# Cross attention on one core: the small buffers declared behind the large ones

## The chip, the cores and the metric

One core of a Trainium2 chip runs the whole program. The metric is the device time of one execution in microseconds (us). TensorE (PE in the profile; its weight loads are PEld) does the matmuls, VectorE (DVE), ScalarE (ACT) and GpSimd (POOL) the rest; SyncE (SP) issues the transfers.

## The reference

For each of 32 sequences, x and y are [256 channels, 1024 positions] in float32, and the four weights are shared:

```python
x_q = jnp.einsum('oc,bcn->bno', w_qk, y)
x_k = jnp.einsum('oc,bcn->bon', w_qk, x)
x_v = jnp.einsum('oc,bcn->bon', w_v, x) + b_v[None, :, None]
energy = jnp.einsum('bnc,bcm->bnm', x_q, x_k)
attention = jax.nn.softmax(energy, axis=-1)
attention = attention / (1e-07 + attention.sum(axis=1, keepdims=True))
x_r = jnp.einsum('bcn,bnm->bcm', x_v, attention)
x_r = jax.nn.relu(jnp.einsum('oc,bcn->bon', w_t, x - x_r) + b_t[None, :, None])
return x + x_r
```

## The kernel before

All buffers stay for the whole run; there are no pools. Each call of `sb` takes the next free bytes of a partition, in the order of the calls, in multiples of 32 bytes. Every engine's program is written out in order, with semaphores; nothing is scheduled by a planner.

To keep float32 precision with the type float32r, an operand is split into a high and a low part, and a product is three matmuls: high with high, high with low, low with high. A matmul has two operands in SBUF: the stationary one, 128 columns (512 bytes of a partition) that a weight load brings into the array, and the moving one, 512 or 256 columns (2048 or 1024 bytes) that streams past. The weight load of the next matmul runs while the present one streams. PE's work for one sequence is, in this order (names as the prediction uses them):

- **G** (`g_block`, L644, 24 matmuls): for the next sequence, w_qk^T w_qk (`g_hi`, `g_lo`) against x, 512 columns.
- **PV** (`pv_pass`, L685): stationary `z_hi`/`z_lo`, moving the attention rows `p_hi`/`p_lo`, 512 columns; 24 matmuls behind G, 96 in a sequence.
- the column sums (`add_quadrants`, L692), for which DVE then makes the inverse (`col_inverse`) and scales PV's result (`scale`).
- **Z** (`z_half`, L653, 2 x 24 matmuls): stationary x, moving `hnT` (the weights w_v and w_t joined), 256 columns. ACT (`z_high`) and DVE (`z_low`) then split the result; `z_low` stands behind `scale` on DVE.
- the products (`product`, L593, 84 in a sequence): the energies, in seven products p1 to p7 of a Strassen-like scheme, for each of four pairs of row blocks; stationary y (`y_hi`, `y_lo`), moving `gx_hi`/`gx_lo`. p1 of the first pair waits for `z_low` of half 0, p5 for that of half 1. p6 waits for the copy of p1's result by ACT (`copy_b`, L291, to `ev`).
- **W** (`w_half`, `w_block`, L661, 4 quarters of 6 matmuls) between the products of the first pair: stationary `wtT`, moving the previous sequence's x, 512 columns.

The order in the first pair is p1, W, p6, p5, W, p7, p3, p2, p4, W, W, and then the second pair follows with p1, p5, p2, p6. On DVE `energy_out` (L431) adds parts of the energies and takes the row maxima when p2 and p4 are done; ACT then runs the exponentials (L300) of both rows, `p_high` (L308) of the first, and only then `copy_b` of the second pair.

In the program as built, `g_hi` begins at byte 16512 of a partition. Its place and that of others, as bytes past the last multiple of 2 KB, is:

| buffers | before | after the change |
|---|---|---|
| g, hnT, wtT | 128 | 128 |
| x, y_raw, y, gx, ev, z, p, colsum, turn_buf | 1824 | 128 |
| res | 256 | 128 |
| same_row, zeros | 288, 800 | 288, 800 |

A stationary operand is a block of 512 bytes of such a buffer, so it begins at this place plus 0, 512, 1024 or 1536; a moving operand of 512 columns begins at this place itself, `hnT`'s at this place or 1024 further.

Of the kernel before, what the change touches and what calls it, by code (L numbers as in the profile page):

```python
# [10 lines left out]
P = 128  # L11
# [24 lines left out]
def xattn_kernel(nc: bass.Bass, x: bass.AP, y: bass.AP, w_qk: bass.AP, w_v: bass.AP, b_v: bass.AP,  # L36
                 w_t_T: bass.AP, b_t: bass.AP, out: bass.AP):
    B, C, N = x.shape
    KT = C // P
# [12 lines left out]
    with ctx:  # L52
        def sb(name, shape, dt=FP32):
            return ctx.enter_context(nc.sbuf_tensor(name, shape, dt))
# [4 lines left out]
        g_hi, g_lo = sb("g_hi", [P, KT, C], FP32R), sb("g_lo", [P, KT, C], FP32R)  # L59
        hnT_hi, hnT_lo = sb("hnT_hi", [P, KT, C], FP32R), sb("hnT_lo", [P, KT, C], FP32R)  # L60
        wtT_hi, wtT_lo = sb("wtT_hi", [P, KT, C], FP32R), sb("wtT_lo", [P, KT, C], FP32R)
        bv_sb, bt_sb = sb("bv_sb", [P, KT]), sb("bt_sb", [P, KT])
        eps_wb, bias, neg_bias = sb("eps_wb", [P, KT]), sb("bias", [P, KT]), sb("neg_bias", [P, KT])
        same_row = sb("same_row", [P, P])
        zeros = sb("zeros", [P, C])

        x_sb = [sb(f"x_sb{i}", [P, KT, N]) for i in range(2)]
        x_hi = [sb(f"x_hi{i}", [P, KT, N], FP32R) for i in range(2)]
# [13 lines left out]
        colsum = sb("colsum", [P, N])  # L82

        turn_buf = sb("turn_buf", [P, N])
        s_part, s_eps, s_inv = (sb(name, [P, N // Q]) for name in ("s_part", "s_eps", "s_inv"))
        neg_max, row_sum, row_inv = (sb(name, [P, NT]) for name in ("neg_max", "row_sum", "row_inv"))
        res = sb("res", [P, KT, N])

        wqk_sb = res[:, 0, 0:KT * C].rearrange("p (k c) -> p k c", k=KT)
        wv_sb = res[:, 0, KT * C:2 * KT * C].rearrange("p (k c) -> p k c", k=KT)  # L90
# [738 lines left out]
```

## Time and profile before

| | |
|---|---|
| median of 3 runs | 1884.51 us (1882.46 to 1885.28) |
| profiled execution | 1884.3 us, span 1882.5 us |
| granted clock of TensorE, mean | 0.999 of full |
| PE, PEld busy | 1875.4, 1571.5 us |
| DVE, ACT, POOL busy | 1464.6, 1299.8, 781.4 us |
| moved to and from HBM | 101.46 MB, 54 GB/s |

The span is that of the profiled execution between its first and last instruction; the 1.8 us to its own time lie outside it. PE's busy time is a union of matmul records that overlap, each from its start to a modelled end, so how far apart matmuls start says more than how long a record is. One sequence takes about 58 us, and all but the first and last look alike.

### The profile page before, as it was taken

Reading aid. Unit: us, or ns where it says so; the run is one execution under the profiler, and the core shown is the slowest. Engines: PE = TensorE matmul, PEld = TensorE weight load, DVE = VectorE, ACT = ScalarE, POOL = GpSimd, SP = SyncE. Lnnn points to the kernel's source line nnn. Section 1 sums busy time; section 2 is a strip of 40 time slices with the busy share of each in tenths; the row PEclk is TensorE's granted clock in tenths of the full one; section 3 lists DMA queues with packets and bytes.
Section 4 is the critical chain, followed back from the end, with each engine's and each line's share of the span. In section 5 each row is a group of like instructions: output and inputs, shape, how many; then the busy total and the mean of one; then the engine's idle time right before and its main releaser. Section 6 shows DMA issues by size and latency. Waiting matters only on the chain.

```text
span 1882.5 us, 26348 instructions
## 1 busy us (share of the span) xinstructions
PE 1875.4 (100%) x8948; PEld 1571.5 (83%) x8948; DVE 1464.6 (78%) x1843; ACT 1299.8 (69%) x1793; POOL 781.4 (42%) x420
## 2 busy tenths in 40 slices
PE   9999999999999999999999999999999999999999
PEld 7888888888888888888888888888888888888887
DVE  6888777787777877778777788777787777877777
ACT  6677666677666776667766677666677666776664
POOL 5552444533444324444244452444533444324430
PEclk9999999999999999999999999999999999999999
DMA  3111111011110111111111111111011110111100
GB/s 106 52 39 46 68 67 67 22 49 62 67 67 28 62 45 67 67 45 45 45 67 67 51 38 45 67 67 67 22 50 61 67 67 29 60 45 67 68 12 34
DMA packets 33946, 101.93 MB, mean 54 GB/s; under 512 B 4208, under 2 KB 4976, under 8 KB 33904
## 3 DMA queue, kind: packets, MB, share of 16 engines
q1 hardware_dynamic: 33360, 101.46, 15.0%
q8 instruction: 14, 0.23, 0.0%
q14 instruction: 28, 0.23, 0.0%
q10 hardware_dynamic: 544, 0.00, 0.0%
HBM read 67.90 MB, written 33.55 MB: 54 GB/s over the span
## 4 chain that ended last, share of the span: by engine, by line
PE 99%; ACT 1%; DVE 0%; issue 0%; DVEq 0%
PE pv L685 37%; PE row_b L593 18%; PE row_a L593 14%; PE pv L661 10%; PE row_b L653 5%; PE row_a L653 5%; PE row_b L644 5%; PE row_a L644 5%; PE row_a L692 0%; PE pv L767 0%; PE pv L653 0%; ACT p_sb L300 0%; ACT p_hi L308 0%; PE pv L775 0%; PE row_b L803 0%; DVE colsum L449 0%
## 5 line engine op out<-in xcount | busy, mean ns | idle before, releaser
L198 POOL TENSOR_TENSOR y_lo<-y_raw,y_hi 128x896 fp32r<-128x896 f32 x128 | 279.4, 2206 | 582.3 <-ACT y_hi L262 393.1
L456 DVE SCALAR_TENSOR_TENSOR p_lo<-p_sb,row_inv,p_hi 128x1024 fp32r<-128x1024 f32 x256 | 328.3, 1283 | 94.4 <-ACT p_hi L308 94.4
L291 ACT ACTIVATE ev<-row_b 128x512 f32<-128x512 f32 x384 | 228.4, 595 | 198.4 <-PE row_b L593 198.3
L183 POOL TENSOR_TENSOR x_lo<-x_sb,x_hi 128x1024 fp32r<-128x1024 f32 x63 | 152.5, 2422 | 444.8 <-ACT x_hi L250 444.8
L300 ACT ACTIVATE p_sb<-p_sb,neg_max 128x1024 f32<-128x1024 f32 x256 | 295.0, 1153 | 46.3 <-DVE neg_max L431 42.2
L308 ACT ACTIVATE p_hi<-p_sb,row_inv 128x1024 fp32r<-128x1024 f32 x256 | 292.4, 1142 | 33.4 <-PE pv L685 30.8
L449 DVE SCALAR_TENSOR_TENSOR colsum<-p_sb,row_inv,colsum 128x1024 f32<-128x1024 f32 x224 | 290.3, 1296 | 8.7 <-DVE row_inv L439 0.8
L685 PE MATMUL pv<-p_hi,z_hi 128*128 128x512 f32 x1024 | 274.8, 390 | 0.0
L685 PE MATMUL pv<-p_hi,z_lo 128*128 128x512 f32 x1024 | 273.8, 389 | 0.0
L685 PE MATMUL pv<-p_lo,z_hi 128*128 128x512 f32 x1024 | 273.8, 389 | 0.0
L685 PEld LDWEIGHTS pv<-p_hi,z_hi 128*128 128x128 f32 x1024 | 192.2, 188 | 40.9
L685 PEld LDWEIGHTS pv<-p_hi,z_lo 128*128 128x128 f32 x1024 | 192.2, 188 | 40.3
L685 PEld LDWEIGHTS pv<-p_lo,z_hi 128*128 128x128 f32 x1024 | 192.1, 188 | 40.0 <-DVE p_lo L456 0.2
L431 DVE CUSTOM_DVE_ANT_0 p_sb<-row_a,ev 128x1024 f32<-128x1024 f32 x128 | 156.5, 1223 | 70.1 <-PE row_a L593 70.1
L593 PE MATMUL row_b<-gx_hi,y_hi 128*128 128x512 f32 x512 | 201.5, 394 | 2.4 <-DVE gx_lo L391 1.3
L593 PE MATMUL row_b<-gx_lo,y_hi 128*128 128x512 f32 x512 | 199.9, 390 | 0.0
L593 PE MATMUL row_b<-gx_hi,y_lo 128*128 128x512 f32 x512 | 199.8, 390 | 0.0
L431 DVE CUSTOM_DVE_ANT_0 p_sb<-row_b,ev 128x1024 f32<-128x1024 f32 x128 | 156.5, 1223 | 10.9 <-PE row_b L593 10.8
L208 POOL TENSOR_TENSOR gx_lo<-ev,gx_hi 128x1024 fp32r<-128x1024 f32 x63 | 150.0, 2406 | 1.3 <-ACT gx_hi L280 1.3
L593 PE MATMUL row_a<-gx_hi,y_hi 128*128 128x512 f32 x384 | 150.2, 391 | 0.2 <-ACT ev L295 0.2
L593 PE MATMUL row_a<-gx_lo,y_hi 128*128 128x512 f32 x384 | 150.1, 391 | 0.0
L593 PE MATMUL row_a<-gx_hi,y_lo 128*128 128x512 f32 x384 | 150.0, 391 | 0.0
(129 smaller groups left out, 3581.2 us busy)
## 6 DMA issues: line engine op xcount, KB each, us to landing
x_sb<-x SPq DMA_DIRECT2D x64, 512.0 KB, 3.8
out<-res SPq DMA_DIRECT2D x62, 512.0 KB, 2.9
y_raw<-y SPq DMA_DIRECT2D x64, 256.0 KB, 3.6
y_raw<-y SPq DMA_DIRECT2D x32, 512.0 KB, 3.6
out<-res SPq DMA_DIRECT2D x4, 256.0 KB, 2.0
res<-w_qk SPq DMA_DIRECT2D x1, 256.0 KB, 3.6
res<-w_t_T SPq DMA_DIRECT2D x1, 256.0 KB, 7.1
res<-w_v SPq DMA_DIRECT2D x1, 256.0 KB, 7.2
```

The source lines that it names most:

```text
L198: nc.gpsimd.tensor_tensor(y_lo[:, :, cols], y_raw[:, 1:8, cols], y_hi[:, :, cols].bitcast(FP32), ALU.subtract).then_inc(y_lo_done, 1)
L291: nc.scalar.activation(ev[:, to, :], bank_b, ACT.Copy, scale=scale).then_inc(b_copied, 1)
L300: nc.scalar.activation(p_sb[r][:, :], p_sb[r][:, :], ACT.Exp, scale=-1.0, bias=neg_max[:, j:j + 1], accum_out=row_sum[:, j:j + 1]).then_in ...
L308: nc.scalar.activation(p_hi[r][:, :], p_sb[r][:, :], ACT.Copy, scale=row_inv[:, j:j + 1]).then_inc(p_hi_done, 1)
L431: nc.vector.tensor_tensor_reduce(out=p_sb[r][:, :], in0=(row_a, row_b)[r][:, :], in1=ev[:, 2 * r:2 * r + 2, :].rearrange("p k n -> p (k n) ...
L449: nc.vector.scalar_tensor_tensor(out=colsum[:, :], in0=p_sb[r][:, :], scalar=inv, in1=colsum[:, :], op0=ALU.mult, op1=ALU.add).then_inc(ac ...
L456: nc.vector.scalar_tensor_tensor(out=p_lo[r][:, :], in0=p_sb[r][:, :], scalar=row_inv[:, j:j + 1], in1=p_hi[r][:, :].bitcast(FP32), op0=AL ...
L593: last = nc.tensor.matmul(dst, a[:, ya, rows_of(t)], g[:, gb, :], start=start and n == 0, stop=n == 2, skip_group_check=not start)
L644: last = nc.tensor.matmul(dst, g[:, kt, rows_of(half)], v[par][:, kt, cols_of(h)], start=(kt == 0 and n == 0), stop=(kt == KT - 1 and n == 2))
L653: last = nc.tensor.matmul(dst[:, i * C:(i + 1) * C], v[par][:, kt, rows_of(h * NP + i)], w[:, kt, :], start=(kt == 0 and n == 0), stop=(kt ...
L661: last = nc.tensor.matmul(pv[:, mt, cols_of(h)], w[:, kt, rows_of(mt)], v[par][:, kt, cols_of(h)], start=False, stop=(kt == KT - 1 and n = ...
L685: last = nc.tensor.matmul(pv[:, mt, cols_of(h)], z[:, j, rows_of(mt)], p[r][:, cols_of(h)], start=(t + r + n == 0), stop=(t == NP - 1 and ...
```

## The change

The declarations of the five bias buffers, of `same_row` and of `zeros` move from behind the weights to the end, and `res` moves ahead of the small statistics. Nothing else is edited. The instructions of every engine are the same ones in the same order, and only their SBUF addresses differ, as in the table above.

```diff
--- before.py
+++ after.py
@@ -59,10 +59,6 @@
         g_hi, g_lo = sb("g_hi", [P, KT, C], FP32R), sb("g_lo", [P, KT, C], FP32R)
         hnT_hi, hnT_lo = sb("hnT_hi", [P, KT, C], FP32R), sb("hnT_lo", [P, KT, C], FP32R)
         wtT_hi, wtT_lo = sb("wtT_hi", [P, KT, C], FP32R), sb("wtT_lo", [P, KT, C], FP32R)
-        bv_sb, bt_sb = sb("bv_sb", [P, KT]), sb("bt_sb", [P, KT])
-        eps_wb, bias, neg_bias = sb("eps_wb", [P, KT]), sb("bias", [P, KT]), sb("neg_bias", [P, KT])
-        same_row = sb("same_row", [P, P])
-        zeros = sb("zeros", [P, C])
 
         x_sb = [sb(f"x_sb{i}", [P, KT, N]) for i in range(2)]
         x_hi = [sb(f"x_hi{i}", [P, KT, N], FP32R) for i in range(2)]
@@ -82,9 +78,14 @@
         colsum = sb("colsum", [P, N])
 
         turn_buf = sb("turn_buf", [P, N])
+        res = sb("res", [P, KT, N])
+
+        bv_sb, bt_sb = sb("bv_sb", [P, KT]), sb("bt_sb", [P, KT])
+        eps_wb, bias, neg_bias = sb("eps_wb", [P, KT]), sb("bias", [P, KT]), sb("neg_bias", [P, KT])
+        same_row = sb("same_row", [P, P])
+        zeros = sb("zeros", [P, C])
         s_part, s_eps, s_inv = (sb(name, [P, N // Q]) for name in ("s_part", "s_eps", "s_inv"))
         neg_max, row_sum, row_inv = (sb(name, [P, NT]) for name in ("neg_max", "row_sum", "row_inv"))
-        res = sb("res", [P, KT, N])
 
         wqk_sb = res[:, 0, 0:KT * C].rearrange("p (k c) -> p k c", k=KT)
         wv_sb = res[:, 0, KT * C:2 * KT * C].rearrange("p (k c) -> p k c", k=KT)
```

## Rows read from the trace of the kernel before

**Rows 1.** The page: span, busy time, clock in 40 slices, chain by engine.
```profile
span 1882.5 us, 26348 instructions
...
PE 1875.4 (100%) x8948; PEld 1571.5 (83%) x8948; DVE 1464.6 (78%) x1843; ACT 1299.8 (69%) x1793; POOL 781.4 (42%) x420
...
PEclk9999999999999999999999999999999999999999
...
PE 99%; ACT 1%; DVE 0%; issue 0%; DVEq 0%
```

**Rows 2.** Chain that ended last, 524 to 583 us: start us, us, what.
```profile
524.24 4.54 PE pv L685 x20
528.78 2.81 PE row_b L644 x12
...
534.39 5.46 PE pv L685 x24
...
542.95 2.88 PE row_a L653 x24
...
546.55 1.40 PE pv L661 x6
...
553.45 2.81 PE pv L661 x12
...
558.30 0.69 PE row_b L593 x3
```

**Rows 3.** Groups on PE, shapes apart: busy us, mean ns of one, idle before.
```profile
L685 PE MATMUL pv<-p_hi,z_hi 128*128 128x512 f32 x1024 | 274.8, 390 | 0.0
...
L661 PE MATMUL pv<-x_hi,wtT_hi 128*128 128x512 f32 x256 | 101.6, 397 | 0.0
...
L775 PE MATMUL pv<-zeros 128*128 128x256 f32 x10 | 2.3, 379 | 0.0
...
L792 PE MATMUL pv<-res 128*128 128x256 f32 x8 | 1.9, 379 | 0.0
```

**Rows 4.** Timeline of PE: start us, us, instructions, 520 to 550 us.
```profile
534.23 1.09 PE L685 MATMUL pv<-p_hi,z_hi 128*128 128x512 f32 x4
535.16 1.07 PE L685 MATMUL pv<-p_hi,z_lo 128*128 128x512 f32 x4
...
548.48 0.39 PE L593 MATMUL row_a<-gx_hi,y_hi 128*128 128x512 f32 x1
```

**Rows 5.** Timeline of DVE, 520 to 560 us, idle time and its releaser last.
```profile
540.04 0.19 DVE L470 TENSOR_SCALAR s_eps<-row_a 128x32 f32<-128x32 f32 x1 [2.57 <-PE row_a L692]
...
544.32 1.22 DVE L416 TENSOR_TENSOR z_lo<-row_b,z_hi 128x1024 fp32r<-128x1024 f32 x1
546.92 1.23 DVE L416 TENSOR_TENSOR z_lo<-row_a,z_hi 128x1024 fp32r<-128x1024 f32 x1 [1.39 <-ACT z_hi L286]
...
552.80 1.23 DVE L431 CUSTOM_DVE_ANT_0 p_sb<-row_a,ev 128x1024 f32<-128x1024 f32 x1 [0.76 <-PE row_a L593]
```

**Rows 6.** Timeline of the weight loads, 545 to 546.5 us.
```profile
545.43 0.19 PEld L653 LDWEIGHTS row_a<-hnT_hi,x_lo 128*128 128x128 f32 x1
545.59 0.19 PEld L593 LDWEIGHTS row_b<-gx_hi,y_hi 128*128 128x128 f32 x1
```

**Rows 7.** Timeline of PE, 545.6 to 562 us.
```profile
552.38 0.39 PE L593 MATMUL row_a<-gx_hi,y_lo 128*128 128x512 f32 x1
```

**Rows 8.** Timeline of ACT, 550 to 560 us.
```profile
554.07 1.15 ACT L300 ACTIVATE p_sb<-p_sb,neg_max 128x1024 f32<-128x1024 f32 x1 [0.99 <-DVE neg_max L431]
...
557.41 0.57 ACT L291 ACTIVATE ev<-row_b 128x512 f32<-128x512 f32 x1
```

**Rows 9.** Timeline of the weight loads, 557 to 559.5 us.
```profile
557.69 0.19 PEld L593 LDWEIGHTS row_a<-gx_hi,y_lo 128*128 128x128 f32 x1
558.03 0.19 PEld L593 LDWEIGHTS row_b<-gx_hi,y_hi 128*128 128x128 f32 x1
```

**Rows 10.** Waits, whole span: us in total, times, longest us.
```profile
PEld row_b L593 <- ACT ev L291: 5.9, 28, 1.6
```

## The prediction

> **What bounds the kernel now.** First the page: PE is busy 1875.4 us of a span of 1882.5, and the chain that ended last is PE for 99% [rows 1]. So the time is the sum of the paces at which matmuls follow each other, plus the few places where a weight load comes late. The change moves no instruction, only addresses. So the question is whether a matmul's pace in this trace depends on where its two operands lie. The chain's pieces tell: in one sequence's 58 us, length by count is the pace [rows 2].
>
> - PV matmuls (L685, z against p, both 1824 bytes past a multiple of 2 KB): 20 in 4.54 us, 227 ns each.
> - G matmuls (L644, g at 128, x at 1824): 12 in 2.81 us, 234 ns each.
> - W matmuls (L661, wtT at 128, x at 1824): 6 in 1.40 and 12 in 2.81 us, again 234 ns.
> - Z matmuls (L653, x at 1824 against hnT at 128, only 256 columns wide): 24 in 2.88 us, 120 ns.
>
> The groups by shape repeat it over the run: a PV matmul is recorded with 390 ns, a W matmul of the same shape with 397 [rows 3]. Same shape, same type, a granted clock of 9 in every slice [rows 1], and 7 ns apart; what differs is the pair of addresses. A second sign says that it is a matter of falling into step: the first four PV matmuls behind the G block start at 534.23 and the next four at 535.16 [rows 4]. That is 0.93 us for four, 232 ns each, although their addresses are PV's; all 24 take 5.46 us [rows 2], so the other 20 take 4.53, 226.5 each. I use 226.7 as the pace in step. Operands that begin at the same place find this step and stay in it; those of G and W never do. Why the step exists no row says.
>
> A rule speaks against all this. The Trainium skill, "TensorE: Matmul & The Clock Gate", section "Step-by-step: what each phase is for", has weight loads and moving operand on two independent read ports, so that loading the next weights takes nothing from the running matmul; by it the change is worth 0 us. The trace does not agree as it stands: 227 against 234 ns for one shape [rows 2].
>
> **The change part by part.** All operands of these four kinds then begin 128 bytes past a multiple of 2 KB. Their weights start at that plus a multiple of 512 bytes, in PV and products as in G, W and Z; so the pairs of G and W come to stand as those of PV and the products (L593) stand today. I take 226.7 ns for them.
>
> *G.* 24 matmuls, two pieces like that of 2.81, take 5.62 us and become 24 x 0.2267 = 5.44: 0.18 us. The PV matmuls behind it no longer have to fall into step: 5.46 - 5.44 = 0.02. Nothing else paces this stretch: p_hi, p_lo and the last maxima were made before, and no wait of PE is recorded here. 0.20 us per sequence.
>
> *W, first two quarters* (2 x 6 among the first products): 2 x (1.40 - 1.36) = 0.08 us. The products between them are out of step today too, but the first few behind Z will still be, so I count nothing for them. One wait comes close: p5 (548.48, its weights one pace earlier, 548.25 [rows 4]) needs z_lo, which DVE ends at 546.92 + 1.23 = 548.15 [rows 5]. PE arrives some 0.06 us sooner; 0.10 us are there.
>
> *W, last two quarters* (12 in one piece): 2.81 - 2.72 = 0.09 us, and these I count as lost. Behind them PE comes to p6 of the second pair, whose weight load waits for ACT's copy. From PE's last row_a matmul (552.38 [rows 7]) DVE takes the maxima (552.80, idle before until that matmul [rows 5]), ACT works without a pause from 554.07 to the end of the copy at 557.41 + 0.57 = 557.98 [rows 8], and the load goes at 558.03 instead of 557.69 + 0.23 = 557.92 [rows 9]. It is 0.11 us late already, and the list of waits has it 28 times [rows 10]. Today the piece there shows only 0.69 for 0.68 us [rows 2], so the slack of a load under its predecessor is just used up. PE 0.09 sooner means 0.09 more waiting, since the chain starts from PE itself.
>
> *Z.* Its pace in the new place no row shows. Below, at the same 120 ns, nothing changes. Were it faster, nothing would be gained: DVE starts at 540.04 on PE's column sums (idle 2.57 before), works on to z_lo at 544.32 + 1.22 = 545.54 [rows 5], and the load of the next product goes at 545.59, 0.04 us after its turn (545.43 + 0.12) [rows 6]. DVE's chain, not Z, sets that moment. Were Z slower, the first 0.04 us would be hidden. So the near end is 0. The far end is a Z worse by what separates W from PV, 7 ns: 48 x 7 = 0.34 - 0.04 = 0.30 us per sequence. I take no change, since the nearest row is Z's own, and W's 7 ns are those of a 512-column shape. By the Trainium skill, "TensorE: Matmul & The Clock Gate", section "Back-to-back issue gap", a warm matmul follows the last after its columns over 2.4 plus 2.5 ns, an estimate of 216 ns for PV and 109 for Z; PV in step and Z today would both stand 11 ns above it, which would leave Z where it is, and no row here shows that gap itself.
>
> *PV and products* keep their relation and change only the absolute place (1824 to 128). I take 0. The nearest rows: fp32 matmuls on zeros (800 past 2 KB) and on the weights in res (256 past) are recorded with the same 379 ns [rows 3]. DVE, ACT, POOL and the DMAs wait for PE more than it waits for them; a change of theirs would show only in the two chains above, and I take 0.
>
> *Sum.* 31 sequences x (0.20 + 0.08) = 8.7 us. At the start, 24 matmuls of G (L781, L786): 24 x 7 ns = 0.17. At the end, 24 of W: 0.17. Together 9.0 us. The profiled execution took 1884.3 us (span 1882.5 and 1.8 around it), 0.2 under the median of the runs shown: 1884.3 - 9.0 = 1875.3 us.
>
> **Rivals.**
>
> *The address does nothing*, and G and W are slow for another reason, such as weights from small tensors low in memory: 1884.3 us. For it, place and tensor go together in this trace. Against it, PV itself runs at 232 ns until it is in step. 8%. The skill's rule of two independent read ports, above, ends at the same time.
>
> *Z worsens* by the 7 ns above: 31 x 0.30 = 9.3 us back, 1884.6 us. For it, Z's stream is half as long, so what suits 512 columns need not suit it. Against it, 120 ns are what it has while out of place. 6%; with smaller losses of Z, or another late load that eats W's first quarters (31 x 0.08 = 2.5 us, 1877.8), 15% more, still under 1880.7.
>
> *p6's wait does not take the 0.09 us*, and the products gain too: 31 x 0.09 = 2.8 us more, about 1872 us. 15%.
>
> *PV and products lose their step* (the other side): what holds them could be the absolute place. They are 3 x 1024 + 32 x 84 = 5760 matmuls; at G's pace each costs 7 ns more, 40 us, 1884.3 + 40 = 1925 us (G and W then gain nothing). It decides from 9.0 us / 5760 = 1.6 ns per matmul upward. Only the fp32 rows speak against it. 5%.
>
> *They speed up too*: the shortest full-width records, those of the fp32 matmuls, have 379 ns, 11 under PV's 390 [rows 3]. If PV and products came down to that, it would be up to 5760 x 11 ns = 63 us, less what ACT's and DVE's chains then hold back: 1812 to 1868 us. Against it, nothing in the trace ties those 11 ns to a place. 4%.
>
> **How the numbers follow.** Forecast 1875.3 us, with 47% for it within 1.5 us. A measurement of this kernel tells about 0.2% (3.8 us) from no change, so faster means under 1880.7. To faster count the forecast 47, the small losses 15, the missing wait 15 and the speed-up 4: 81%. Same: the useless address 8 and most of Z's full loss, 5: 13%. Slower: the lost step 5, a Z beyond its bound 1: 6%. The range goes from 1868 (W's last quarters, the products and the edges gained) to 1882 (a good part of Z's loss) and leaves out some 2 in 10, at the useless address, the lost step and the speed-up.
>
> **What would show it.** Right: pieces of 12 G or W matmuls last 2.72 us, the PV piece after G 5.44, p6's load waits 0.09 us more (its line in the list of waits grows from 5.9 to about 8.5 us), PV stays at 226.7. If Z becomes faster, the load before the first product waits for DVE by as much. Wrong: G and W still at 234, or a Z piece longer than 2.92 us, or PV's pieces of 20 longer than 4.54.

## The result and the profile after

| | median | runs | against before |
|---|---|---|---|
| before | 1884.47 us | 6 (1882.46 to 1885.28) | |
| after | 1876.06 us | 6 (1875.25 to 1876.65) | 0.9957 (95%: 0.9946 to 0.9967) |

The change takes 8.4 us; 9.0 were forecast. The profiled execution took 1876.65 us. The page of the changed kernel, as in [rows 1]:

```profile
span 1874.8 us, 26348 instructions
...
PE 1867.6 (100%) x8948; PEld 1571.5 (84%) x8948; DVE 1462.5 (78%) x1843; ACT 1299.7 (69%) x1793; POOL 781.7 (42%) x420
...
PEclk9999999999999999999999999999999999999999
...
PE 99%; ACT 1%; DVE 0%; issue 0%; DVEq 0%
```

The span is 7.7 us shorter and PE is still the chain. The chain's pieces in one sequence of the changed kernel (start us, us, what; lines are one higher than before), against [rows 2]:

```profile
522.71 4.53 PE pv L686 x20
527.25 2.72 PE row_b L645 x12
...
532.68 5.45 PE pv L686 x24
...
541.23 2.88 PE row_a L654 x24
...
544.83 1.38 PE pv L662 x6
...
547.57 1.36 PE pv L662 x6
...
551.65 2.72 PE pv L662 x12
...
556.41 0.79 PE row_b L594 x3
```

G now takes 2.72 us for 12 matmuls (2.81 before), the last two quarters of W the same 2.72, PV behind G 5.45 (5.46), Z 2.88 as before. PV's 20 take 4.53. Only W's first quarter, behind Z, is still partly out of step (1.38). The last piece, p6 of the second pair, has grown from 0.69 to 0.79 us. Its weight loads, against [rows 9]:

```profile
555.80 0.19 PEld L594 LDWEIGHTS row_a<-gx_hi,y_lo 128*128 128x128 f32 x1
556.24 0.19 PEld L594 LDWEIGHTS row_b<-gx_hi,y_hi 128*128 128x128 f32 x1 [0.25 <-ACT ev L292]
```

The load goes at 556.24 where 555.80 + 0.23 = 556.03 was its turn, so it is 0.21 us late instead of 0.11, and the row names ACT's copy. Over the span, as in [rows 10]:

```profile
PEld row_b L594 <- ACT ev L292: 10.1, 33, 1.6
```

The load of the first product behind Z stands as in [rows 5, 6]; first the changed kernel's z_low from DVE's timeline, then the weight loads at the end of Z from PE's (start us, us):

```profile
538.31 0.19 DVE L471 TENSOR_SCALAR s_eps<-row_a 128x32 f32<-128x32 f32 x1 [2.37 <-PE row_a L693]
...
542.60 1.21 DVE L417 TENSOR_TENSOR z_lo<-row_b,z_hi 128x1024 fp32r<-128x1024 f32 x1
```

```profile
543.71 0.19 PEld L654 LDWEIGHTS row_a<-hnT_hi,x_lo 128*128 128x128 f32 x1
543.87 0.19 PEld L594 LDWEIGHTS row_b<-gx_hi,y_hi 128*128 128x128 f32 x1
```

DVE ends z_low at 542.60 + 1.21 = 543.81, and the load follows at 543.87, 0.04 us after its turn.

Averaged over the 30 whole sequences of each trace, from start to start of matmuls, a sequence takes 58.13 us before and 57.87 after. Its parts in ns:

| part | matmuls | before | after | change |
|---|---|---|---|---|
| G | 24 | 5613 | 5440 | -173 |
| PV behind G | 24 | 5467 | 5448 | -19 |
| column sums and Z | 50 | 5969 | 5976 | +7 |
| first products up to the end of p4 | 21 | 4844 | 4806 | -38 |
| W, first two quarters | 12 | 2797 | 2740 | -57 |
| W, last two quarters | 12 | 2808 | 2720 | -88 |
| p1, p5, p2 of the second pair | 9 | 2050 | 2039 | -11 |
| p6 of the second pair and PV behind it | 7 | 1606 | 1712 | +106 |
| the rest | 119 | 26975 | 26983 | +8 |

### The profile page after: what moved, and what is told of

Its sections match the earlier page's. It is cut to its first block, busy times and chain, and to the rows that moved or that the text cites. A ratio compares the mean times of both kernels' runs of the same rounds, so it can differ in the third digit from the quotient of the medians.

```text
span 1874.8 us, 26348 instructions
## 1 busy us (share of the span) xinstructions
PE 1867.6 (100%) x8948; PEld 1571.5 (84%) x8948; DVE 1462.5 (78%) x1843; ACT 1299.7 (69%) x1793; POOL 781.7 (42%) x420
## 4 chain that ended last, share of the span: by engine, by line
PE 99%; ACT 1%; DVE 0%; issue 0%; DVEq 0%
PE pv L686 37%; PE row_b L594 19%; PE row_a L594 14%; PE pv L662 9%; PE row_b L654 5%; PE row_a L654 5%; PE row_a L645 4%; PE row_b L645 4%; PE row_a L693 0%; PE pv L768 0%; PE pv L654 0%; PE pv L772 0%; ACT ev L292 0%; ACT p_sb L301 0%; PE row_b L804 0%
```

## The experiments

In each, the unused bytes are a buffer that nothing reads; nothing else is edited unless shown. A place is given below as bytes past the last multiple of 2 KB, a pair of operands by a difference: the moving operand's place minus the stationary one's, modulo 256; only 256 and 1024 are named as they stand.

**1. The same places, the buffers where they were.**

```diff
+        sb("pad_x", [P, 88])          # 352 bytes, kernel before
         x_sb = [sb(f"x_sb{i}", [P, KT, N]) for i in range(2)]
```

> The kernel before with 352 unused bytes ahead of x, so that the small buffers stay between the weights and x but all matmul operands begin 128 past 2 KB. Theory (the relation of the two operands' places counts): as the changed kernel, 1876 us, G pieces of 12 in 2.72 us. Rival (the order of the buffers, or how far apart weights and x lie, counts): 1884 us, 2.81 us.

Measured: 1875.72 us, ratio 0.9958 (0.9941 to 0.9975). The chain:

```profile
526.35 2.72 PE row_b L645 x12
...
550.76 2.72 PE pv L662 x12
```

G and W keep 2.72 us for 12. So it is not the order of the buffers, and not what lies between weights and x, but the place.

**2. All at the old place of the large ones.**

```diff
+        sb("pad_g", [P, 424])         # 1696 bytes, changed kernel
         g_hi, g_lo = sb("g_hi", [P, KT, C], FP32R), sb("g_lo", [P, KT, C], FP32R)
```

> The changed kernel with 1696 unused bytes ahead of the first weights: all operands begin 1824 past 2 KB, the place that x, z, p, y and gx had before. Theory (relation): 1876 us and 226.7 ns for G, W, PV and the products. Rival (the absolute place counts, 1824 being no multiple of 64): G and W stay at 234 ns, about 1884 us.

Measured: 1875.56 us, ratio 0.9953 (0.9936 to 0.9969). The chain:

```profile
527.12 2.72 PE row_b L646 x12
...
551.53 2.72 PE pv L663 x12
```

The absolute place does nothing that shows; the relation of the two operands does it.

**3 and 4. How equal the places must be.** Both edit the changed kernel. In the first the buffers ahead of hnT, wtT and x have 64, 32 and 32 bytes; in the second 992, 1824 and 256 (`[P, 248]`, `[P, 456]`, `[P, 64]` in the same three places).

```diff
         g_hi, g_lo = sb("g_hi", [P, KT, C], FP32R), sb("g_lo", [P, KT, C], FP32R)
+        sb("pad_h", [P, 16])
         hnT_hi, hnT_lo = sb("hnT_hi", [P, KT, C], FP32R), sb("hnT_lo", [P, KT, C], FP32R)
+        sb("pad_w", [P, 8])
         wtT_hi, wtT_lo = sb("wtT_hi", [P, KT, C], FP32R), sb("wtT_lo", [P, KT, C], FP32R)
...
+        sb("pad_x", [P, 8])
         x_sb = [sb(f"x_sb{i}", [P, KT, N]) for i in range(2)]
```

> The changed kernel with W's operands 32 bytes apart, Z's 64, G's 128 (modulo 2 KB); PV and products untouched. If only the same place modulo 512 keeps step: G 234 ns (5.6 us for 24), W 234, total about 1884 us. If any multiple of 64 does: G 226.7 (5.44 us), W 234 (2.81 us for 12), total about 1879. If 32 will do: all 226.7, 1876. Z: 120 ns on the average in any case.

Measured: 1882.97 us (one run). The chain of the first, and its weight loads at the end of Z:

```profile
528.01 2.79 PE row_b L648 x12
...
547.16 0.68 PE row_b L597 x3
...
552.69 2.79 PE pv L665 x12
```

```profile
544.24 0.19 PEld L657 LDWEIGHTS row_a<-hnT_lo,x_hi 128*128 128x128 f32 x1
544.35 0.19 PEld L657 LDWEIGHTS row_a<-hnT_hi,x_lo 128*128 128x128 f32 x1
544.79 0.19 PEld L597 LDWEIGHTS row_b<-gx_hi,y_hi 128*128 128x128 f32 x1 [0.25 <-DVE z_lo L420]
```

> The changed kernel with W's operands 256 bytes apart, G's 1024, Z's 32. Same place modulo 512: W 234 ns, G 226.7. Multiples of 64: both 226.7, total about 1876 us. Same place modulo 2 KB in the strict sense: both 234 ns, about 1884 us. Z at 120 ns on the average.

Measured: 1875.47 us (one run). The chain:

```profile
526.70 2.72 PE row_b L648 x12
...
540.65 2.84 PE row_a L657 x24
...
551.11 2.72 PE pv L665 x12
```

G at 128 and W at 32 are out of step (2.79 us for 12, 233 ns); W at 256 and G at 1024 are in step. Neither 64 nor 2 KB is the measure; 256 is the smallest step that works in these runs, and the changed kernel's equal places are more than is needed. The first run held a surprise: Z at a difference of -64, which is 192 modulo 256, loads its weights every 0.11 us (544.24, 544.35) instead of 0.12. It gained nothing by it: the load of the next product goes at 544.79, 0.33 us after its turn, and its row names z_low.

**5. Other differences, PV and the products too.** The changed kernel with the three buffers of 3 at 96, 32 and 96 bytes (`[P, 24]`, `[P, 8]`, `[P, 24]`), and two more, ahead of gx and of p:

```diff
+        sb("pad_gx", [P, 16])
...
+        sb("pad_p", [P, 48])
```

> The changed kernel with the moving operand's place minus the stationary one's, modulo 256, at 224 for G, 128 for Z, 96 for W, 64 for the products, 192 for PV. Theory (only places equal modulo 256 keep step): all are out of step, 512-column matmuls at about 233 ns; the 5760 of PV and products cost 5760 x 6.5 ns = 37 us, total about 1920 us. Rival (equal places are only one of several good relations, as Z at 192 with 113 ns suggests): PV at 192 comes below 226.7 ns, to 220 if the 6.7 ns that Z gained come per weight load, and the total falls or stays under 1885 us. Rival (the absolute place, if it counts at all): PV and products stay at 226.7.

Measured: 1908.95 us (one run). The chain:

```profile
529.95 4.67 PE pv L691 x20
534.61 2.80 PE row_b L650 x12
...
548.88 2.84 PE row_a L659 x24
...
559.43 2.81 PE pv L667 x12
...
562.93 1.38 PE row_a L599 x6
```

PV takes 4.67 us for 20 (233 ns), G 2.80 and W 2.81 for 12, Z 2.84 for 24, the products 1.38 for 6 (230 ns). So the products at 64 lose 3 ns, not 6.5, which is 9 of the 11 us (2688 x 3.5 ns) by which the total is under what was expected; PV at 192 is slower, not faster. The first rival falls: of the differences tried with 512 columns, only multiples of 256 keep step, though it was one difference per kind. The second falls as well: PV and products do depend on the relation.

**6. The wait behind W taken away.**

```diff
-                copy_b(b, t, 0, EV_S1, -1.0)
+                if t != 1 or first:
+                    copy_b(b, t, 0, EV_S1, -1.0)
...
+                if t == 0 and not first:
+                    copy_b(b, 1, 0, EV_S1, -1.0)
                 p_high(b, t, 0, first)
```

> The changed kernel with ACT's first copy of the second pair ahead of p_high of the first pair (not in the first sequence). Theory (p6's late load takes back what the last two quarters of W gained): its load comes on time, p6's first pace falls from 327 to 227 ns, 31 x 0.10 = 3.1 us less, 1873 us. Rival (the time goes to the next wait: PV, which needs that p_high, waits instead): the gap moves behind p6, 1876 us.

Measured: 1873.00 us, ratio 0.9939 (0.9926 to 0.9953), 3.1 us under the changed kernel. p6 and the four PV matmuls behind it in the chain, and the waits:

```profile
555.56 0.68 PE row_b L597 x3
556.25 0.93 PE pv L689 x4
```

```profile
PEld row_b L597 <- ACT ev L292: 2.3, 2, 1.6
```

p6 takes 0.68 us again, and its wait is gone except in the first sequence. PV, whose p_high now comes later, takes 0.93 us for four, as it did without this edit (0.92), so the rival gets nothing here.

**7. The same edit on the kernel before.** The diff is that of 6.

> The kernel before with ACT's copy ahead of p_high, places as before. Theory (p6's load was late there too, but under its predecessor; the wait costs time only since the change): at most 0.02 us per sequence less, 1884 us. Rival (p6's wait cost as much before, and copy_first is a gain that has nothing to do with the places): 3 us less, 1881.4 us.

Measured: 1885.12 us, ratio 1.0004 (0.9994 to 1.0013). The waits of that run, against [rows 10]:

```profile
PEld row_b L596 <- ACT ev L291: 2.3, 2, 1.6
```

The wait of 0.11 us was there and went, and no time came of it. It begins to cost only when the change makes PE earlier. The traces together say how: from the first to the second matmul of p6 it is 230 ns where the load is 0.11 us late (before), 247 at 0.13 (the first run of 3 and 4), 327 at 0.21 (after), and 227 where it is on time.

**8. DVE's chain shortened too.** As in 6, and on DVE:

```diff
                 scale(b, 0)
-                scale(b, 1)
                 z_low(b + 1, 0)
+                scale(b, 1)
                 z_low(b + 1, 1)
```

> As copy_first, and on DVE z_low of half 0 ahead of the second scale. Theory (DVE's chain sets the start of the first product): that load comes on its turn, 0.035 us per sequence or 1.1 us less, 1872 us, unless another load behind it comes late. Rival (z_low waits for ACT and holds up the second scale, and W's third quarter with it): 1873 us or more.

Measured: 1872.20 us, ratio 0.9934 (0.9921 to 0.9948). The second half of Z and the first product behind it:

```profile
539.85 2.88 PE row_a L657 x24
542.73 0.69 PE row_b L597 x3
```

The product takes 0.69 us instead of 0.72: its load now comes on its turn. 0.8 us by the medians is within the scatter of the runs; the trace is what shows it: a sequence takes 0.033 us less than in 6, where 0.035 was expected.

**9. Z at its better place alone.** Buffers of 192 and 64 bytes in the changed kernel:

```diff
         g_hi, g_lo = sb("g_hi", [P, KT, C], FP32R), sb("g_lo", [P, KT, C], FP32R)
+        sb("pad_h", [P, 48])
         hnT_hi, hnT_lo = sb("hnT_hi", [P, KT, C], FP32R), sb("hnT_lo", [P, KT, C], FP32R)
+        sb("pad_w", [P, 16])
         wtT_hi, wtT_lo = sb("wtT_hi", [P, KT, C], FP32R), sb("wtT_lo", [P, KT, C], FP32R)
```

> The changed kernel with only hnT moved, so that Z's operands stand 192 apart modulo 256 and Z runs at 113.3 ns; no order is changed. Theory (DVE's chain sets the start of the first product): 48 x 6.7 = 0.32 us per sequence turn into a longer wait of p1's weight load for z_low, total 1876 us. Rival (Z's pace counts by itself): 10 us less, 1866 us.

Measured: 1875.88 us, ratio 0.9952 (0.9936 to 0.9969): as the changed kernel. The list of waits (us in total, times, longest us), and the weight loads at the end of Z:

```profile
PEld row_b L596 <- DVE z_lo L419: 7.1, 28, 0.3
```

```profile
543.18 0.19 PEld L656 LDWEIGHTS row_a<-hnT_lo,x_hi 128*128 128x128 f32 x1
543.29 0.19 PEld L656 LDWEIGHTS row_a<-hnT_hi,x_lo 128*128 128x128 f32 x1
543.73 0.19 PEld L596 LDWEIGHTS row_b<-gx_hi,y_hi 128*128 128x128 f32 x1 [0.25 <-DVE z_lo L419]
```

Z is 48 x 6.7 ns faster and the first product's load waits 0.3 us for z_low. DVE's chain sets the moment, as the prediction had it.

**10. All three.** The diffs of 6, 8 and 9 together, on the changed kernel.

> As copy_and_z_low_first, and hnT placed so that Z's operands stand 192 apart modulo 256 (G, W, PV, products stay equal). Theory: Z at 113.3 ns is worth 48 x 6.7 = 0.32 us per sequence once DVE's chain no longer sets its end: up to 31 x 0.32 = 10 us less than with the orders alone, 1862 us. Rival (another load, p5's or p1's, waits for z_low, which starts from Z itself): only a part of it comes, 1865 to 1872 us.

Measured: 1861.46 us, ratio 0.9878 (0.9863 to 0.9893), the fastest version. The chain:

```profile
536.87 2.72 PE row_a L659 x24
539.59 0.69 PE row_b L599 x3
540.28 1.36 PE pv L667 x6
```

Z's second half takes 2.72 us, and the product follows it in 0.69. Against 8 that is 10.7 us, all of 31 x 0.32 and a little more, as W behind Z is in step from its first matmul (1.36).

## Why the prediction was right, and where it was not

**That the pace hangs on the relation of places** (7 ns of 234 in G and W) held: 226.7 ns in the trace after, and experiments 1 and 2 separate it from order, distance and absolute place. The equal places that the prediction worked with are more than these runs need: differences of 256 and 1024 bytes do as well (experiment 4).

**G** was forecast at 0.18 + 0.02 us per sequence and measured 0.173 + 0.019.

**W's first two quarters** were forecast at 0.08 us, with nothing for the products between them. They gave 0.057, the products up to p4 0.038. The mis-sized term is the step behind Z: it was put among the products alone, but it takes some eight matmuls here, and so reaches into W's first quarter (1.38 us); the products further on, which were out of step before because of W, are in step now. Both together, 0.095, are 0.015 over the sum's term.

**W's last two quarters** were counted as lost to p6's wait. They gained 0.088 + 0.011 with the products behind them, and p6 with the PV behind it lost 0.106. Experiments 6 and 7 show that it is this wait: without it 3.1 us come back, and only in the new places. The list of waits was forecast to grow to about 8.5 us and shows 10.1, because 33 waits are listed instead of 28, not because one is longer than thought.

**Z** was forecast unchanged in pace and without weight in the sum. Both held, the second by experiment 9. The first was luck: Z runs at an even 120.0 ns in its new place (a difference of 0) and at 119.8 on the average in its old one (96), but at 113.3 at 192 and about 118 at 128 and 224, so the old row said little about a new place. A reason given for it, that W's 7 ns belong to a 512-column shape, is nearer to the matter than it was meant: for Z, the one float32r kind with 256 columns, other differences are good. The prediction's other argument, that Z and PV in step stand 11 ns above one gap and Z would therefore stay, falls with experiments 9 and 10, where Z runs at 113.3 beside PV at 226.7. The formula for that gap (the Trainium skill, "TensorE: Matmul & The Clock Gate", "Back-to-back issue gap") is given there for an isolated matmul. Each matmul here follows a weight load of its own.

**PV and the products** were counted at 0 and stayed: the rest of a sequence, which is theirs, changed by 8 ns. Experiments 2 and 5 show that their relation holds them in step, not their absolute place.

**Per sequence** the sum has 0.28 us and the traces 0.265: G and the two terms behind Z give 0.287, and p6's wait, Z and the rest take 0.022 of it back.

**The ends** were forecast at 0.34 us. G's 24 matmuls at the start and W's 24 at the end gave 0.13 and 0.12, the first few behind a pause being still out of step. Yet the span shows a loss: the sequences gain 31 x 0.265 = 8.2 us, the span only 7.7. The first matmuls of the two traces say where it is, eight on zeros, eight on the weights in res, ten on zeros (start us, us); first of before, then of after:

```profile
1.19 3.78 PE L767 MATMUL pv<-zeros 128*128 128x256 f32 x8 [1.19 <-DVE zeros L548]
4.76 2.05 PE L771 MATMUL pv<-res 128*128 128x256 f32 x8
6.65 2.32 PE L775 MATMUL pv<-zeros 128*128 128x256 f32 x10
```

```profile
1.19 3.78 PE L768 MATMUL pv<-zeros 128*128 128x256 f32 x8 [1.19 <-DVE zeros L549]
4.77 2.89 PE L772 MATMUL pv<-res 128*128 128x256 f32 x8
7.50 2.32 PE L776 MATMUL pv<-zeros 128*128 128x256 f32 x10
```

The eight on the weights take 0.84 us longer, and it is the clock that does it, not the place of res. In both traces the eight ahead of them start 427 ns apart (the first two aside) and the ten behind them 216. The pace changes among the eight on the weights, at 5.08 us before and at 6.78 after, and there the clock records of each trace begin, at full clock; the 1.00 that the profile gives for the time ahead of that rests on no record. So PE, which has run matmuls back to back since 1.19 us, stays at the lower of its two levels (1.2 GHz) for 1.70 us longer, and at half the pace that costs 0.85 us.

The moment differs with the buffers in the same place: 6.78 in experiment 6, 6.15 in 8. With res elsewhere it is 5.16 in 1, 5.60 in 7 and 4.25 in the first run of 3 and 4. In all of them the paces are 427 ns up to it and 216 behind it. Without this the span would have fallen by 8.5 us. The sum did not hold the term, and that the medians come as near as 8.4 to the forecast of 9.0 owes something to chance, as this moment moves from run to run.

**The rule that spoke against the change**, two independent read ports (the Trainium skill, "TensorE: Matmul & The Clock Gate", "Step-by-step: what each phase is for"), does not hold here as the prediction used it, as a reason why places cannot matter: the same matmuls with the same loads run at 226.7 or 234 ns by where their two operands begin. The same skill's "SBUF — State Buffer", section "Who interferes with whom", says that PE never waits on anyone. These runs are no case of another engine and leave that as it is; what they show is a pace that depends on the relation of PE's own two operands.

What inside the chip makes the step, and why 192 is good for Z's 256 columns and bad for PV's 512, stays open: no run here looks below the pace of single matmuls.

## What to carry to other kernels

Where matmuls of one shape run at two paces in a trace, compare where their operands begin: here pairs whose places differ by a multiple of 256 bytes run 512 columns of float32r in 226.7 ns, all others tried in 229 to 234, and a few unused bytes set that for each pair by itself. Before counting the gain, look for the next late weight load behind each stretch that gets faster, and for the engine whose chain it follows; a load that was already 0.11 us late gave back here all that W's last two quarters gained, and another order on ACT freed it again.

## What the runs showed that was not expected

- Z, with 256 columns, has another best difference among those tried: it runs at 113.3 ns at 192, at 120.0 at 0, and at 118 on the average at 224 and at 128. No other float32r kind has 256 columns, so that the width decides it is not shown.
- A weight load may be 0.11 us late under a matmul of 227 ns and cost next to nothing (experiment 7); what comes on top was lost whole, 0.02 us at 0.13 and 0.10 at 0.21.
- Out of step, the paces need not be noise: G at 224 alternates 235.0 and 231.7 ns in every sequence of the trace.
